# Experts' loop written out, with the first expert's first weights fetched during the choice

**Profiler page.** The page is one execution under the profiler, slowest core; times in us unless marked ns, Lnnn a source line. Parts: engine busy times, 40 slices in busy tenths (PEclk is TensorE's granted clock), DMA queues, the critical chain, the costliest instruction groups (busy, mean ns, idle before and its releaser), DMA issues. The chain is left out here.

```text
span 2599.8 us, 34453 instructions
## 1 busy us (share of the span) xinstructions
PE 2247.2 (86%) x10471; PEld 1787.6 (69%) x10471; DVE 1691.3 (65%) x3173; ACT 1003.9 (39%) x1673; POOL 1040.0 (40%) x1253
## 2 busy tenths in 40 slices
PE   7998999999999206999999999999999999999500
PEld 4487777777777104888888878878878878888400
DVE  6673655655555685767676777767677767766365
ACT  4563233332322103444444444444444444444143
POOL 5612554554554401443335243324424342531144
PEclk9999999999999557999999999999999999999855
DMA  8984433434321107677767667766776676678398
GB/s 292 312 290 156 154 139 123 145 135 142 133 106 65 42 4 123 114 131 126 124 119 133 115 110 126 126 110 118 135 122 119 122 121 116 112 133 173 80 330 326
DMA packets 389188, 370.36 MB, mean 142 GB/s; under 512 B 33936, under 2 KB 301216, under 8 KB 382912
## 3 DMA queue, kind: packets, MB, share of 16 engines
q1 hardware_dynamic: 358352, 315.83, 51.2%
q0 software_dynamic: 19264, 34.63, 7.9%
q10 hardware_dynamic: 11440, 18.10, 2.0%
HBM read 265.04 MB, written 103.43 MB: 142 GB/s over the span
## 5 line engine op out<-in xcount | busy, mean ns | idle before, releaser
L1352 PE MATMUL bank<-e_xet,e_w 128*128 128x512 f32 x3072 | 738.1, 390 | 13.2 <-issue 8.4
L1352 PE MATMUL bank<-e_w,e_hr 128*128 128x512 f32 x3072 | 741.0, 391 | 5.2 <-DVE e_hr L1484 5.2
L1352 PEld LDWEIGHTS bank<-e_xet,e_w 128*128 128x128 f32 x3072 | 577.8, 188 | 135.5 <-issue 15.6
L1352 PEld LDWEIGHTS bank<-e_w,e_hr 128*128 128x128 f32 x3072 | 573.6, 188 | 128.2 <-DVE e_hr L1484 9.3
L1625 POOL DMA_INDIRECT e_xe<-xn,e_idx_part x240 | 315.8, 1316 | 471.2 <-issue 423.2
L1431 ACT ACTIVATE e_h<-bank,b 128x512 f32<-128x512 f32 x256 | 176.3, 689 | 718.8 <-issue 471.6
L1484 DVE TENSOR_TENSOR e_hr<-e_h,e_hr 128x512 fp32r<-128x512 f32 x256 | 176.1, 688 | 348.8 <-ACT e_hr L1433 347.5
L803 PE MATMUL bank<-m_xt,w_in 128*128 128x512 f32 x1536 | 372.5, 398 | 6.1 <-DVE m_xt L986 6.1
L803 PEld LDWEIGHTS bank<-m_xt,w_in 128*128 128x128 f32 x1536 | 287.1, 189 | 73.8 <-DVE m_xt L986 6.4
L1424 ACT CAST e_w<-e_w1t 128x512 fp32r<-128x512 f32 x256 | 158.3, 618 | 143.0 <-DVE e_w2t L1471 143.0
L803 PE MATMUL bank<-w_out,m_yr 128*128 128x512 f32 x768 | 188.0, 400 | 2.4 <-DVE m_yr L1042 2.2
(11 more groups left out here) (244 smaller groups left out, 2445.1 us busy)
## 6 DMA issues: line engine op xcount, KB each, us to landing
e_w1n<-in_L_ffn_fc_weight_dram SPq DMA_DIRECT2D x256, 256.0 KB, 7.1
e_w2n<-in_L_ffn_fc_weight_dram SPq DMA_DIRECT2D x256, 256.0 KB, 7.9
raw<-decay SPq DMA_DIRECT2D x16, 1088.0 KB, 6.1
acc<-m_zero SPq DMA_DIRECT2D x16, 1056.0 KB, 5.3
f_ac<-acc SPq DMA_DIRECT2D x16, 1056.0 KB, 7.7
xg<-in_L_attn_x_dram SPq DMA_DIRECT2D x16, 1024.0 KB, 7.4
x_turned<-at_in SPq DMA_DIRECT2D x16, 1024.0 KB, 4.9
at_in<-x_turned SPq DMA_DIRECT2D x16, 1024.0 KB, 5.4
```

The lines of the kernel that those rows point to most:

```text
L1352: ins = pe.matmul(bank, w, m, start=first_mm and n == 0, stop=last_mm and n == len(ops) - 1)
```

**Timings so far.**

| What | Before |
|---|---|
| Time, median of 3 runs | 2605.43 us (2602.84 to 2606.27) |
| Profiled execution, its own time | 2601.66 us |
| Profiled execution, span | 2599.8 us |
| TensorE matmul busy | 2247.2 us (86% of the span) |
| VectorE busy | 1691.3 us (65%) |
| ScalarE busy | 1003.9 us (39%) |
| GpSimd busy | 1040.0 us (40%) |
| Mean TensorE clock granted, share of full | 0.937 |

**Task.**

```python
logits = xn @ router_weight.T + router_bias
probs = jax.nn.softmax(logits, axis=-1)
_, idx = jax.lax.top_k(logits.T, top_k)          # E = 16 lists of 512 tokens
xe = xn[idx]
h = jnp.einsum('ecd,efd->ecf', xe, fc1_weight) + fc1_bias[:, None, :]
h = jax.nn.gelu(h, approximate=False)            # F = 2048
y = jnp.einsum('ecf,edf->ecd', h, fc2_weight) + fc2_bias[:, None, :]
gates = jnp.take_along_axis(probs.T, idx, axis=1)
contrib = (y * gates[:, :, None]).reshape(-1, d)
output = jnp.zeros((n_tokens, d), dtype=x.dtype).at[flat_idx].add(contrib)
...
x = x + _layernorm(_L0_ffn_ref(_layernorm(x, axis=-1), ...), axis=-1)
```

**Change tried.** A new object `WeightStore` holds the buffers `w1n` and `w2n` and their four semaphores, made before `choose`. SyncE issues the loads of quarters 0 and 1 of expert 0 in `choose`, after the loads of the bias and before the store of the probabilities; `experts` loads from the third quarter on. In `experts` VectorE turns the first weights before it makes the second expert's one-hot tiles, and the one-hot steps stand between the copies of the gathered rows. On all five engines the eight pairs are written out in place of `peeled`, so every expert's number is a constant of the program. The other engines' loops change as SyncE's does.

```diff
@@ -128,8 +128,9 @@
         c.mixer_weights.close()
         c.routing(ctx)
         x1_ring = ctx.enter_context(nc.sbuf_tensor("x1_ring", [P, RING, GT, D], F32))
-        choose(nc, c, fc1_bias)
-        experts(nc, c, fc1_weight, fc2_weight, fc2_bias, x1_ring)
+        store = WeightStore(nc, ctx, fc1_weight, fc2_weight)
+        choose(nc, c, fc1_bias, store)
+        experts(nc, c, store, fc2_bias, x1_ring)
         finish(nc, c, of, x1_ring)
@@ -177,6 +178,25 @@
         self.iota_lo = sb("iota_lo", [P, LO], BF16)
         self.iota_tile = sb("iota_tile", [P, TILES], BF16)
         self.iota_p = sb("iota_p", [P, 1], F32)
+
+
+class WeightStore:
+
+
+    def __init__(self, nc, ctx, fc1_weight, fc2_weight):
+        shape = [P, 2, FT // 4 * P // BLK, P]
+        self.w1n = ctx.enter_context(nc.sbuf_tensor("e_w1n", shape, F32))
+        self.w2n = ctx.enter_context(nc.sbuf_tensor("e_w2n", shape, F32))
+        w1_in0, w1_in1, w2_in0, w2_in1 = sems(nc, ctx, "e_w1_in0", "e_w1_in1", "e_w2_in0", "e_w2_in1")
+        self.w1_in, self.w2_in = [w1_in0, w1_in1], [w2_in0, w2_in1]
+        self.w1v = fc1_weight.rearrange("e (q n b) (i d) -> e q i b n d", q=4, b=BLK, i=DT)
+        self.w2v = fc2_weight.rearrange("e (n b) (q i f) -> e q i b n f", q=4, b=BLK, i=DT)
+
+    def load(self, eng, e, q):
+        for part in range(DT):
+            rows = slice(BLK * part, BLK * (part + 1))
+            eng.dma_start(self.w1n[rows, q % 2], self.w1v[e, q, part]).then_inc(self.w1_in[q % 2], 16)
+            eng.dma_start(self.w2n[rows, q % 2], self.w2v[e, q, part]).then_inc(self.w2_in[q % 2], 16)
 
 
 def sems(nc, ctx, *names):
@@ -1109,6 +1129,8 @@
             for h in range(2):
                 for i in range(DT):
                     sp.dma_start(b1n[:, h, BLK * i:BLK * (i + 1)], rows[i, 2 * E * h:2 * E * (h + 1)]).then_inc(loaded, 16)
+            for q in range(2):
+                store.load(sp, 0, q)
             sp.wait_ge(probs_ready, 1)
             by_tile = c.probs.ap().rearrange("(j g p) e -> p g j e", g=G, p=P)
             for g in range(G):
...
@@ -1334,12 +1352,11 @@
                     sp.dma_start(b2[:, j], b2v[e]).then_inc(b2_in[j], 16)
                     for q in range(4):
                         n = 4 * e + q
-                        need(sp, w_turned, Q * (n - 1))
-                        for part in range(DT):
-                            rows = slice(BLK * part, BLK * (part + 1))
-                            sp.dma_start(w1n[rows, q % 2], w1v[e, q, part]).then_inc(w1_in[q % 2], 16)
-                            sp.dma_start(w2n[rows, q % 2], w2v[e, q, part]).then_inc(w2_in[q % 2], 16)
-            peeled(sp, PAIRS, pair)
+                        if n > 1:
+                            sp.wait_ge(w_turned, Q * (n - 1))
+                            store.load(sp, e, q)
+            for i in range(PAIRS):
+                pair(i)
             for g in range(RING):
                 sp.dma_start(x1_ring[:, g], x1v[g]).then_inc(x1_in, 16)
             sp.wait_ge(x1_in, 16 * RING)
...
@@ -1560,15 +1579,17 @@
             list_blocks(0)
             list_of(0)
             index(0, 0)
-            for k in range(4):
-                one_hot(1, k)
+            turn_weights(0, 0)
+            turn_weights(0, 1)
+            one_hot(1, 0)
             order_rows(0)
+            weight_tails(0, 0)
             order_rows(1)
-            turn_weights(0, 0)
+            one_hot(1, 1)
             order_rows(2)
+            one_hot(1, 2)
+            one_hot(1, 3)
             order_rows(3)
-            turn_weights(0, 1)
-            weight_tails(0, 0)
             for d in range(DT):
                 token_tails(0, 0, d)
             weight_tails(0, 1)
...
```

More of the change, by code:

```diff
@@ L1071, in _, with choose @@
             dve.wait_ge(lgt_ready, GROUPS)
-def choose(nc, c, fc1_bias):
+def choose(nc, c, fc1_bias, store):
     with ExitStack() as ctx:
@@ L1266, in _, with experts @@
             own.then(dve.tensor_copy(c.pos_lo[:], flat(pos_d)))
-def experts(nc, c, fc1_weight, fc2_weight, fc2_bias, x1_ring):
+def experts(nc, c, store, fc2_bias, x1_ring):
     with ExitStack() as ctx:
@@ L1272, in experts @@
         Q = FT // 4
-        NB = Q * P // BLK
-        w1n = sb("e_w1n", [P, 2, NB, P])
-        w2n = sb("e_w2n", [P, 2, NB, P])
+        w1n, w2n, w1_in, w2_in = store.w1n, store.w2n, store.w1_in, store.w2_in
         w1t = sb("e_w1t", [P, 2, DT * P])
@@ L1301, in experts @@
         tokens = sb("e_tokens", [HI, LO])
-        names = ("started w1_in0 w1_in1 w2_in0 w2_in1 b2_in0 b2_in1 w_turned w1_head w1_tail w2_head w2_tail "
+        names = ("started b2_in0 b2_in1 w_turned w1_head w1_tail w2_head w2_tail "
                  "h_done h_ready h_head h_tail y_done y_read hot_eq hot list_done list_copied tokens_ready idx_ready "
                  "xe_in row_in0 row_in1 row_in2 row_in3 rows_ordered rows_turned gp_in xe_turned xe_head xe_tail gate_ready share_ready shared x1_in e_pool_own").split()
-        (started, w1_in0, w1_in1, w2_in0, w2_in1, b2_in0, b2_in1, w_turned, w1_head, w1_tail, w2_head, w2_tail,
+        (started, b2_in0, b2_in1, w_turned, w1_head, w1_tail, w2_head, w2_tail,
          h_done, h_ready, h_head, h_tail, y_done, y_read, hot_eq, hot, list_done, list_copied, tokens_ready, idx_ready,
@@ L1308, in experts @@
             nc, ctx, *["e_" + n for n in names])
-        w1_in, w2_in, b2_in = [w1_in0, w1_in1], [w2_in0, w2_in1], [b2_in0, b2_in1]
+        b2_in = [b2_in0, b2_in1]
         row_in = [row_in0, row_in1, row_in2, row_in3]
-        w1v = fc1_weight.rearrange("e (q n b) (i d) -> e q i b n d", q=4, b=BLK, i=DT)
-        w2v = fc2_weight.rearrange("e (n b) (q i f) -> e q i b n f", q=4, b=BLK, i=DT)
         b2v = bass.AP(fc2_bias.tensor, fc2_bias.offset, [[D, E], [0, P], [1, D]])
@@ L1415, in pair @@
                     down(e, FT - 1)
-            peeled(pe, PAIRS, pair)
+            for i in range(PAIRS):
+                pair(i)
         @block.scalar
@@ L1455, in pair @@
                             token_heads(e + 1, 1 - j, f - GATHERED)
-            peeled(act, PAIRS, pair)
+            for i in range(PAIRS):
+                pair(i)
         @block.vector
@@ L1604, in pair @@
                     add_bias(e, j)
-            peeled(dve, PAIRS, pair)
+            for i in range(PAIRS):
+                pair(i)
         @block.gpsimd
@@ L1657, in pair @@
                         fetch(e + 1, i + j, 1 - j)
-            peeled(pool, PAIRS, pair)
+            for i in range(PAIRS):
+                pair(i)
             give(E - 1, 1)
```

**Effect.** The edit saved 0.92% of the run time.

The changed kernel takes 2581.34 us (median of 4 runs, 2579.99 to 2581.93), against 2605.56 us for the kernel before (4 runs, 2602.84 to 2606.27). The ratio is 0.9908 with a 95% interval of 0.9891 to 0.9925: 24.2 us less.

What follows compares the result with a forecast made beforehand. The prediction took TensorE to bound the experts' loop, with TensorE nearly idle at the hand-over before it. 8 us from the start plus 11 from the loop made 19 us, so 2605.4 becomes about 2586 us, between 2578 and 2596.

Steps and rivals of the forecast that it cites:

- the loop: Loop over pairs of experts: written out, TensorE loses fewer waits for issue and VectorE; 12 us counted, 11 us taken.
- the start: Hand-over from the choice to the experts' loop: early weights and VectorE's new order start the first expert matmul 8 us earlier.
- about 2 us less idle time in each of six pairs: Experts' loop: a looped pair has 177.45 of 180 us busy, the written-out first 179.53; 12 us over six pairs.
- two of them lying one pair apart: TensorE's issue waits before 1366.4 and 1546.1 us in the kernel before, said to fit the loop's jump.
- VectorE's 10.6 us of work: Hand-over: turnings 2.8, one-hot 5.2, copies 1.3, tails 1.3 us from 982.4; last copy starts near 993, 7 us earlier.
- The 1 us foreseen for tails that follow their heads more closely: Hand-over: ScalarE has finished the weight heads by the last copy, so the tails follow sooner; about 1 us more.
- The fetch in the choice costs nothing: Weight loads moved into the choice lie under its bisection and add no time.
- The way to the other side: Experts: loading the longer program makes TensorE wait, two 1.7 us waits per expert, 54 us, about 2640 us; slower 0.03.

**Why the prediction came out nearly right.**

The forecast was 2586 us (2578 to 2596), 19 us less than before: 11 us from the loop and 8 from the start. Measured were 2581.34 us, 24.2 us less.

The main cause: TensorE bounds the experts, and the six middle pairs ran in a hardware loop. Each of its five jumps back left TensorE idle for 1.3 to 1.9 us, and writing out the loop made the stretch of the experts 14.3 us shorter. The second cause, about 7 us, is the fetch of the first weights, which no longer shares the DMA engines with the gather of the first tokens. Each alone made the kernel 14.9 and 6.6 us faster, together 21.5 us. The other 2.7 us of the 24.2 are within the scatter of the kernel before, whose median was 2605.56 us beside this result and 2603.03 and 2601.06 us beside the later runs.

**The loop, forecast at 11 us, measured at 14.3: the term that was mis-sized.** The forecast counted about 2 us less idle time in each of six pairs, 12 us, and took a little off without a reason from the trace. With nothing changed but the loop written out, the kernel was 14.9 us faster, and the stretch from the first expert matmul to the last expert's sums went from 1431.74 to 1417.41 us. In the trace of before, TensorE's listed waits there are 8.4 us for issue and 5.2 us for VectorE, 14 waits; in that of the changed kernel 1.4 us in three. That is 12.2 us less. A wait also costs more than its idle time: the matmuls overlap, so that a row of 24 lasts 5.60 us while the next row starts after 5.44, and each wait loses this overlap of 0.16 us. For eleven waits that is an estimated 1.8 us more, so 14.0 us.

Each engine's share of the loop can be told apart once the clock is left out. TensorE's first 24 products of the experts took 7.2 to 8.5 us from run to run, by where the granted clock rose from 0.50 to 1.00, so the part behind them is compared:

- With TensorE alone put back into the loop, this part was 10.4 us longer than in the changed kernel.
- With the four other engines in the loop and TensorE written out, it was 3.2 us longer.
- With all five in the loop it was 15.3 us longer. About 1.6 us of that are a fall of the granted clock to 0.50, right after the longest wait at a jump (2.07 us).
- Without this fall it is 13.7 us, which is the sum of the first two. In the four kernels in which at most GpSimd looped, this part differs by up to 1.2 us (1408.78 to 1410.01), so an effect of looping together below that is not excluded.
- GpSimd alone in the loop cost nothing. How the 3.2 us are shared between VectorE, ScalarE and SyncE was not tried.

That the waits belong to the jump, as the forecast supposed from two of them lying one pair apart, the trace of before shows in full: five waits, before the first product of the third to the seventh pair, and none at the way into the loop or out of it. "Issue" alone would not show it, since an engine that waits for another by a computed value could be listed so too. But with TensorE alone in the loop and all others as in the changed kernel the five waits were there (8.8 us), and with all others in the loop and TensorE written out there was none.

The Trainium skill, page "Runtime: NRT & Kernel Launch", section "Instruction fetch mechanics", says that a taken branch whose target is not among the blocks at hand forces the target to be fetched by DMA before execution goes on. The trace agrees with it. Queue q8 moved 89 packets of instructions in the three kernels where TensorE looped and 76 in the others, whatever the other engines did. These are its lines for the five microseconds before a pair's first product, first at a jump back (1361 to 1366 us of the kernel before), then at the way out of the loop (2259 to 2264 us):

```profile
q8 instruction: 2, 0.03, 3.5%
```

```profile
q8 instruction: 1, 0.02, 1.8%
```

The pair of packets is there at each of the five jumps. The page "Advanced Engine Details and Errata" of the Trainium skill, section "Control Flow Timing", gives about 108 ns for a compare-and-branch; here the measured idle time of TensorE at a jump decides, and it is over ten times as long.

**The start, forecast at 8 us, measured at 7.1.** The direction and the size were right, the reason half so. The forecast took VectorE's 10.6 us of work as what sets the last copy of the rows, near 993 us. It came at 994.51, in a block that was entered 0.6 us later: ahead of the second and the third copy VectorE still waited 1.7 us in all for rows. The gathers set the pace. They landed 3.7 us after their issue instead of 10.6, but the last one was issued 17.9 us after the block's entry (17.5 us before), so by an estimate from these two its rows are there after 21.6 us; the copy came after 21.8. The 1 us foreseen for tails that follow their heads more closely was there (5.31 instead of 6.31 us from the last copy to the first matmul). But with the early fetch and VectorE's old order kept, the last copy came 0.7 us sooner after the entry, and the first matmul only 0.25 us later. The early fetch makes the gain; the new order, which the forecast used to reach its 993 us, makes none that the runs show.

**The fetch in the choice costs nothing: right.** From SyncE's first load there to the block of the experts it took 104.2 us before and 104.1 after, while the mean rate in 860 to 972 us rose from 12 to 53 GB/s.

**The way to the other side, instructions that must be loaded: it did not happen.** These are the instruction queues of the kernel before, and then of the changed one (packets, MB, share of the DMA engines):

```profile
q8 instruction: 89, 1.46, 0.3%
q14 instruction: 43, 0.35, 0.0%
```

```profile
q8 instruction: 76, 1.25, 0.2%
q14 instruction: 66, 0.54, 0.1%
```

Together they moved 1.81 MB before and 1.79 MB after, so the longer program needs no more instruction traffic. The two queues go with different engines. The 89 packets of q8 go with TensorE's loop, as said above. Queue q14 moved 43 packets where the other four engines looped and 66 where they were written out. In the passes from 1366 to 2086 us of the kernel before it moved none, while q8 moved nine packets in each of these four. So TensorE's part of the loop was loaded again on every pass, and that of the other four was not.

**What to carry to other kernels.**

- Where an engine that bounds a stage runs a long body in a hardware loop, look in its timeline for an issue wait before the first instruction of each pass, and count: passes less one, and none at the exit, means the jump. Writing out that one engine's loop is worth about 10 us here, the other four together about 3, and GpSimd alone nothing.
- Loads that have no data dependence on a stage should be issued in a stage with idle DMA engines, above all when they otherwise compete with a small gather that everything waits for. Look first at who ends the wait: reordering the waiting engine's work changed 0.25 us, clearing the queue ahead of the gather about 7.
- Before calling a difference of 1 or 2 us between two traces an effect, look at the granted clock in both. Here it differed by 1.3 us at the start of the experts, and one trace had a fall of 1.6 us at a seam; left in, they make the costs of loops on several engines look as if they did not add up.

**What the runs showed of the hardware that was not expected.**

- TensorE's loop body was fetched again on every pass (nine packets of instructions in each from 1366 to 2086 us, 89 in all against 76 written out), while the other four engines' bodies were not (no packet on their queue in the same time).
- The granted clock can fall at a seam. In the kernel with all engines in the loop the granted clock fell to 0.50 after a wait of 2.07 us, at a price of about 1.6 us; after waits of 1.66 to 1.85 us it did not. Once is not enough to say what decides it.
- In a hardware loop ScalarE's waits are put down otherwise. In the kernel before, and in the runs with ScalarE in the loop, the wait ahead of the activation reads as 471.6 us for "issue" in 162 places; written out, the same wait is put down to TensorE's bank (707.7 us, 249 places). The likely reason, not tested by itself, is that a wait for a computed value has no releaser in this profile. So "issue" on a looping engine need not be a cost of issue.
- GpSimd took 1.32, 2.90, 1.39 and 1.01 us to issue the four first gathers in the new order of VectorE's work, and 2.45, 1.79, 1.01 and 1.01 us with the same fetch in the old one: the first is shorter and the next two longer. Which of VectorE's instructions lengthens an issue was not tried.
